# Issuing the shift-row transfers from ScalarE instead of SyncE in an attention and feed-forward kernel

**Trace summary.** The page is one execution under the profiler, slowest core; times in us unless marked ns, Lnnn a source line. Parts: engine busy times, 40 slices in busy tenths (PEclk is TensorE's granted clock), DMA queues, the critical chain, the costliest instruction groups (busy, mean ns, idle before and its releaser), DMA issues. The chain is left out here.

```text
span 1403.8 us, 27833 instructions
## 1 busy us (share of the span) xinstructions
PE 1195.9 (85%) x8960; PEld 807.6 (58%) x8992; DVE 1202.3 (86%) x3570; ACT 837.5 (60%) x1336; POOL 587.1 (42%) x1392
## 2 busy tenths in 40 slices
PE   3367898988888888888888767999899979977998
PEld 2245676776766766666676543444333334436887
DVE  5678998999999899899989736998899989997886
ACT  2225665656666565657565545664676779993332
POOL 1127787778778787778777640000000000000000
PEclk7679999999999999999999988999999999998999
DMA  3174856566666667575757311222455455556774
GB/s 113 34 161 108 180 137 159 137 159 148 149 157 149 153 144 158 138 158 139 169 127 170 85 38 45 112 91 111 151 188 187 170 179 193 188 179 203 234 237 164
DMA packets 132369, 207.27 MB, mean 148 GB/s; under 512 B 11159, under 2 KB 97050, under 8 KB 126106
## 3 DMA queue, kind: packets, MB, share of 16 engines
q1 hardware_dynamic: 132250, 205.86, 53.6%
HBM read 125.60 MB, written 79.69 MB: 146 GB/s over the span
## 5 line engine op out<-in xcount | busy, mean ns | idle before, releaser
L596 ACT ACTIVATE probs<-psum 128x356 f32<-128x356 f32 x512 | 210.2, 464 | 246.4 <-PE psum L852 246.4
L707 DVE CUSTOM_DVE_ANT_0 psum<-psum,band 128x178 f32<-128x178 f32 x1024 | 317.2, 372 | 40.1 <-PE psum L835 38.5
L1014 PE MATMUL psum<-xnT,w_upT 128*128 (+1 forms) x1152 | 260.8, 384 | 19.1 <-DVE maxima L1238 8.8
L527 POOL TENSOR_SCALAR_AFFINE_SELECT probs<-probs 128x154 f32<-128x154 f32 (+1 forms) x512 | 214.3, 426 | 146.9 <-ACT probs L596 141.0
L835 PE MATMUL psum<-k_stack,q_stack 96*128 96x178 bf16 x1024 | 143.2, 251 | 88.0 <-issue 57.2
L1014 PEld LDWEIGHTS psum<-xnT,w_upT 128*128 128x128 f16 x1152 | 109.7, 99 | 170.0 <-issue 32.2
L536 POOL TENSOR_SCALAR_AFFINE_SELECT probs<-probs 128x254 f32<-128x254 f32 (+1 forms) x512 | 189.1, 393 | 0.0
L835 PEld LDWEIGHTS psum<-k_stack,q_stack 96*128 96x128 bf16 x1024 | 76.5, 100 | 145.4 <-issue 86.6
L707 DVE DVE_READ_ACCUMULATOR2_ANT smax<- 128x1 f32 x1024 | 142.7, 139 | 0.0
L1614 PE MATMUL psum<-w_downT,xnT 128*128 128x256 f16 x1152 | 128.1, 275 | 16.0 <-DVE xnT L1564 16.0
L1014 PE MATMUL psum<-xnT,w_gateT 128*128 (+1 forms) x576 | 125.9, 382 | 8.7 <-DVE xnT L1087 8.7
(11 more groups left out here) (189 smaller groups left out, 2283.7 us busy)
## 6 DMA issues: line engine op xcount, KB each, us to landing
k_parts_scratch<-k_parts SPq DMA_DIRECT2D x32, 384.0 KB, 2.6
q_parts_scratch<-q_parts SPq DMA_DIRECT2D x32, 384.0 KB, 2.6
k_stack<-k_parts_scratch SPq DMA_DIRECT2D x32, 384.0 KB, 5.1
q_stack<-q_parts_scratch SPq DMA_DIRECT2D x32, 384.0 KB, 6.0
gate_scratch<-g_stage SPq DMA_DIRECT2D x16, 768.0 KB, 3.3
g_in<-gate_scratch SPq DMA_DIRECT2D x16, 768.0 KB, 4.6
sig_scratch<-w_gateT SPq DMA_DIRECT2D x32, 384.0 KB, 2.3
sig_again<-sig_scratch SPq DMA_DIRECT2D x32, 384.0 KB, 3.4
```

The costliest lines, as they stand in the source:

```text
L527: nc.gpsimd.affine_select(out=t[:, :, 0:n], in_=t[:, :, 0:n], pattern=[[0, 2], [1, n]], compare_op=ALU.is_ge, fill=0.0, base=WINDOW - off, ...
L596: nc.scalar.activation(ring_tile(probs, b, pair, c)[:].rearrange("p e j -> p (e j)"), scoreT_bank[c][:, 0:2 * SPAN], ACT.Exp, scale=DK ** ...
L707: ins = nc.vector.tensor_tensor_reduce(out=mine, in0=mine, in1=keep["band"][:, t, :], scale=1.0, scalar=-3e38, op0=ALU.add, op1=ALU.max, a ...
L1014: last = nc.tensor.matmul(bank[:], weights[wp][:, c * I + f * P:c * I + (f + 1) * P], x_parts[:, c, bass.ds(j * (2 * TILE) + xp * TILE, TI ...
```

**Timings so far.**

| what | value |
|---|---|
| median of 3 runs | 1411.48 us (1404.42 to 1416.85) |
| the profiled execution | 1405.53 us, its span 1403.8 us |
| granted TensorE clock, mean | 0.941 |
| PE busy | 1195.9 us (85%) |
| DVE busy | 1202.3 us (86%) |
| ACT busy | 837.5 us (60%) |
| POOL busy | 587.1 us (42%) |
| HBM traffic over the span | 146 GB/s |

**Task.**

```python
def _L0_xattn_ref(query, key, value, Wq, bq, Wk, bk, Wv, bv, Wo, bo):   # WINDOW = 50, H = 16, D_K = 16
    q = q * cos + _rotate_half(q) * sin      # query: layernorm(x); key and value: ctx_1024
    k = k * cos + _rotate_half(k) * sin
    scores = jnp.einsum('bhqd,bhkd->bhqk', q, k) / np.sqrt(D_K)
    scores = jnp.where(dist <= WINDOW, scores, -1e9)
    p = jax.nn.softmax(scores, axis=-1)
    out = jnp.einsum('bhqk,bhkd->bhqd', p, v)
    return out.transpose(0, 2, 1, 3).reshape(B, S, D_MODEL) @ Wo.T + bo
x = x + jnp.tanh(g_xattn[0]) * _L0_xattn_ref(_layernorm(x), ctx_1024, ctx_1024, ...)   # x: 32 x 256 x 256
x = x + jnp.tanh(g_ffn[0]) * _L0_ffn_ref(_layernorm(x), w_gate, w_up, w_down)          # quantised gate/up/down
```

**Modification.** The function that issues the transfers of the shift rows moves from the SyncE program to the ScalarE program. There it is called right behind the copy that fills `shiftT`, in slot 4 for the second eight heads and at the end of slot 7 for the first eight. The bytes, the wait on `shiftT_copied` and the semaphores raised are the same; SyncE's program keeps its other steps in their order.

```diff
@@ SyncE
-            def load_shift(b, half):
-                if not b.real:
-                    return
-                reached(sp, shiftT_copied, b, HALVES, half + 1)
-                for k in range(SHIFT):
-                    sp.dma_start(q_stack[b.buf][STACK + k:STACK + k + 1, half * 8:half * 8 + 8, :],
-                                 shiftT[half][k * 8:(k + 1) * 8, :]).then_inc(shift_loaded[half][b.buf], 16)
...
             def steps(rnd, unit):
-                load_shift(Batch(rnd, unit, 2), 0)
                 load_stacks(Batch(rnd, unit, 1), "q")
                 load_x(Batch(rnd, unit, -1))
                 store_x2(Batch(rnd, unit, 4))
                 load_residual(Batch(rnd, unit, 3))
-                load_shift(Batch(rnd, unit, 2), 1)
                 store_parts(Batch(rnd, unit, 0), "k")
                 store_parts(Batch(rnd, unit, 0), "q")
                 load_stacks(Batch(rnd, unit, 0), "k")
@@ ScalarE
+            def load_shift(b, half):
+                if not b.real:
+                    return
+                reached(act, shiftT_copied, b, HALVES, half + 1)
+                for k in range(SHIFT):
+                    nc.scalar.dma_start(q_stack[b.buf][STACK + k:STACK + k + 1, half * 8:half * 8 + 8, :],
+                                        shiftT[half][k * 8:(k + 1) * 8, :]).then_inc(shift_loaded[half][b.buf], 16)
...
                     if slot == 4:
                         shift_copy(b2, 1)
+                        load_shift(b2, 1)
                         copy_outT(b3, 1)
                         middle(b0, "k")
                         high(b0, "q")
...
                     if slot == 7:
                         shift_copy(b1, 0)
+                        load_shift(b1, 0)
```

**Forecast.** A loop through memory, by the store and loads of q, was taken to bound each round; 1.4 us less 0.1 to 0.3 over 31 rounds gave 1411.5 + 37 = 1448 us, range 1422 to 1463.

**Outcome.** Slower: a run takes 1.3% more time than it did.

| what | before | after |
|---|---|---|
| median | 1411.53 us (1404.42 to 1416.85, 4 runs) | 1427.36 us (1424.96 to 1433.51, 4 runs) |
| the profiled execution, its span | 1405.53 us, 1403.8 us | 1433.51 us, 1431.8 us |
| granted TensorE clock, mean | 0.941 | 0.946 |
| PE, DVE, ACT, POOL busy | 1195.9, 1202.3, 837.5, 587.1 us | 1198.0, 1195.3, 829.3, 577.6 us |

The ratio is 1.0128 (95% interval 1.010 to 1.0156): slower by some 14 to 22 us, where 37 were forecast. The profiled execution of after is the slowest of its four and that of before is near its fastest, so the spans, 28 us apart, overstate the difference. What follows looks at single rounds, of which each trace has many; they come from the same two executions and may overstate it too.

A forecast was written before the change was run, and what follows sets the result against it.

The forecast's parts named there:

- What bounds a round: Attention round: a loop through memory, from q's stack landing through ScalarE, GpSimd and the store of q's parts to q's loads.
- The loads of q's stack land hardly sooner: SyncE's loads of q's stack: issued up to 1.4 us sooner, they land only 0.1 to 0.3 us sooner.
- that the DMA engines are full: When q's loads are issued, the DMA share is already 1.07 and k's stack is ahead in the same queue.
- The main cause of the loss: ScalarE, slot 4: issuing adds 1.39 us on the loop, delaying outT, parts of k and q, and exponentials that release GpSimd.
- that the 1.4 us of slot 4 come through whole: From ScalarE's slot 4 through GpSimd: the store and both stack loads all come 1.4 us later.
- that slot 7 is free: End of slot 7: the delay moves copies cT and xT and so TensorE, whose 1.44 us of idle time takes it up.
- The sum: Per round: 1.4 less 0.1 to 0.3, some 1.1 to 1.3 us; over 31 rounds 34 to 40 us.

**Why the prediction had the right direction and too large a size.**

The kernel was forecast at 1448 us, 37 slower; it came out at 1427.36, about 16 slower. That lies inside the range of 1422 to 1463, close to its lower end, but the growth is less than half of the forecast one. The main cause is the one that was named: ScalarE's time for issuing the shift rows in slot 4, on the loop that paces a round. With one idle ScalarE instruction of 1.47 us at that place, and no transfer moved, the kernel took 1426.78 us against 1408.27.

**What bounds a round: right.** A round of the attention was read as a loop: q's stack lands, TensorE resumes (its first score matmul of a batch), ScalarE and GpSimd make the high, middle and last bf16 part of the next q, SyncE stores and reloads them. Taking GpSimd's last part of q ahead of one set of cuts, and changing nothing else, made the kernel before 35 us faster (1377.84 against 1412.59 us).

**The loads of q's stack land hardly sooner: right.** 0.1 to 0.3 us in a round were expected; the stretch from the store of q to TensorE's resumption fell from 12.63 to 12.43 us, 0.20. The loads were issued some 1.4 us sooner (2.83 us behind the store, instead of 4.27), and took 7.3, 7.9 and 8.3 us to land instead of 6.0, 6.3 and 6.9. From the start of the store to the last landing it was 12.54 us before and 12.33 after. The prediction's reason, that the DMA engines are full, fits: in the kernel before their share was 0.99 over 11 us, from 0.5 us behind the store's start, at 192 GB/s. The store and both stacks together are 1920 KB, some 10 us at that rate (an estimate). No run changed the traffic to show it. The Trainium skill, DMA: Bandwidth & Descriptors, "Issuing engines are not separate DMA queues", says that transfers run on the same 16 DMA engines whoever starts them, and that another issuer saves only the time of issuing. The trace agrees: with the shift rows on ScalarE's queue the landing moved by 0.2 us only. The same section calls that time usually small; here it was 1.3 us of ScalarE for two transfers of 4 KB.

**The main cause of the loss: right in kind.** ScalarE's 1.4 us behind its copy in slot 4, on the loop, are what makes the kernel slower. With only the issue of slot 4 moved, the kernel took 1427.59 us against 1408.27; with nothing moved and the idle instruction there, 1426.78 against 1408.27. In total time each is as slow as the whole change; by the round they make up 0.41 to 0.42 of its 0.69 us.

**The step that failed: that the 1.4 us of slot 4 come through whole.** The prediction had the store and both stack loads come 1.4 us later. In the whole change the store came 0.89 us later, counted from the resumption, and with the issue of slot 4 alone moved 0.43. In that run two things took up the rest. ScalarE's next copy had waited 0.23 us in a round for TensorE, and no longer did, so the high part of q and the exponentials came 1.15 us later, and with them GpSimd's cuts of slot 4. Then GpSimd, which does the last part in order behind its cuts, needed 1.62 us for those of slot 4 instead of 2.34, the second pair of the four taking 0.69 instead of 1.13 us. In the kernel before that pair ran beside VectorE's subtraction of two SBUF tensors for q, which itself took 0.89 instead of 0.68 us. VectorE's subtraction had kept its own place in VectorE's order (0.02 us later), and the cuts, coming later, now missed it. The Trainium skill, SBUF — State Buffer, "Who interferes with whom", says that a VectorE instruction with two SBUF inputs contends with a GpSimd instruction that reads SBUF. The trace of the kernel before agrees: cuts of 128x254 took 0.85 us each beside that subtraction and 0.41 beside VectorE's row maxima. No run took the overlap alone away.

**A second step failed: that slot 7 is free.** ScalarE's copy cT stands behind the issue of slot 7. TensorE's longer wait for it, 4.7 us in all before and 43.3 after, was to vanish in its wait for the stack. That wait did shrink, from 1.78 to 0.63 us in a round. But the projection of q comes later as well, and what VectorE does behind it. With only the issue of slot 7 moved the kernel took 1414.41 us against 1408.27: 0.36 us more on the way to the store, 0.17 less behind it. There ScalarE waited 17.5 us in all for VectorE's subtraction for k, 2.3 before, and the exponentials behind that wait released GpSimd's cuts 0.36 us later. In the whole change ScalarE comes too late to wait there. Instead VectorE's subtraction for q comes 0.54 us later than with slot 4 alone and meets the first pair of slot 4's cuts: the four take 1.96 us instead of 1.62. That is 0.34 of the 0.46 us by which the whole change exceeds slot 4 alone on the way to the store.

**The sum, put right.** From the resumption to the store a round grew by 0.89 us (0.43 and 0.36 for the two halves alone), from the store to the resumption it shrank by 0.20: +0.69, against the 1.1 to 1.3 that were forecast. From the first store of q to the last, 31 rounds, the trace grows from 709.1 to 729.0 us, 20 us; with slot 4 alone it grows by 12, with slot 7 alone by 6. Another 7.5 us of the two traces' difference lie between the last store and the first matmul of the feed-forward, 69.4 us long before and 76.9 after. TensorE's granted clock tells them apart. Between its two levels of 1.2 and 2.4 GHz (0.5 and 1.0 of full speed) its mean was 0.82 in the first case and 0.73 in the second, and TensorE was busy 41.2 and 48.7 us with equally many matmuls (start and end us, length, busy time of PE, PEclk, DMA share, GB/s; before, then after):

```profile
780.70:850.10 69.40, 41.22 (x388) 0.82 0.23 56
```

```profile
801.30:878.20 76.90, 48.71 (x388) 0.73 0.21 51
```

With slot 4 alone this stretch took 74.3 us at 0.77, with the idle instruction 69.9 at 0.82, with slot 7 alone 69.3 at 0.82. So the stretch is long where the clock is low. Why the clock differs there, and whether the change has a part in it, stays open.

**What to carry to other kernels.**

Before moving the issue of a transfer to an engine with idle time, find the place in that engine's order where it would stand, and follow what waits behind it; ScalarE was 60% busy here, and 1.4 us at the wrong place cost 19 us. Do not put a delay at the head of an in-order chain into the sum at full size: ask at each later engine when it would have taken up the work anyway, and what it ran beside there. And a wait that swallows a delay is free only if nothing behind the delayed work leads back into the loop.

**What the runs showed of the hardware that was not expected.**

Two transfers of 4 KB kept ScalarE from its next copy for 1.40 us longer, nearly as long as its instruction over 1536 elements of each partition took (1.47 us); on ScalarE's queue one transfer took 0.63 us to issue, on SyncE's 0.69. A later start made GpSimd's cuts faster, as fewer of them ran beside VectorE's subtraction of two SBUF tensors: POOL's busy time over the kernel fell from 587.1 to 567.6 us with the issue of slot 4 moved and to 575.6 with the idle instruction, at the same work.
